# Decoder layer on one core: keys and values of the cross-attention made in the steps of the self-attention, and the stage between the attentions reordered by tile

## The edit

The 16 key tiles, 16 variance products and 20 value tiles of the context leave the middle stage. From step 26 of the self-attention on, over 88 steps, 52 of the steps get one of them: all its matmuls run at the end of the step, into the ring of score banks. VectorE adds the key bias and centres from there (ScalarE did it) and masks the values in one operation instead of two; the scaling by the inverse root and the remainder of the context go from VectorE to GpSimd. The weights of the output projection and the queries get buffers of their own, loaded and split within the self-attention, as are the first two batches of its output; inputs of the middle stage have a buffer for each batch. MID becomes a list of single tiles, in which a batch's transpositions stand between the next batch's rows. Loads for the cross-attention wait on other events.

```diff
-    y_hi = place(nc, "m_y_hi", [2, EC, S], 0, F32R)
-    y_lo = place(nc, "m_y_lo", [2, EC, S], 16 * KB, F32R)
-    a_raw = place(nc, "m_a_raw", [2, EC, S], 32 * KB)
...
+    y_hi = [place(nc, f"m_y_hi{n}", [EC, S], at_ * KB, F32R) for n, at_ in enumerate((156, 68, 22, 38))]
+    y_lo = [place(nc, f"m_y_lo{n}", [EC, S], at_ * KB, F32R) for n, at_ in enumerate((92, 76, 30, 46))]
+    a_raw = [place(nc, f"m_a_raw{n}", [EC, S], at_ * KB) for n, at_ in enumerate((92, 76, 30, 46))]
...
+        FIRST, SPAN = 26, 22
+        CONTEXT = [("k", 0), ("v", 0), ("kvar", 0), ("k", 1), ("v", 1), ("kvar", 1), ("k", 2), ("v", 2), ("kvar", 2),
+                   ("k", 3), ("v", 3), ("v", 4), ("kvar", 3)]
+        context = {FIRST + (i * SPAN) // len(CONTEXT): (m, i // len(CONTEXT), j)
+                   for i, (m, j) in enumerate(CONTEXT * B)}
+        context_step = {key: st for st, key in context.items()}
+        for st, key in context.items():
+            uses[st].append(key)
+        use_order = [key for keys in uses.values() for key in keys]
+        use_at = {key: i for i, key in enumerate(use_order)}
+        reads = [key for key in use_order if key[0] != "kvar"]
+        read_at = {key: i for i, key in enumerate(reads)}
+
+        squared_in = {context_step[key] + 1: key for key in context_step if key[0] == "k"}
+        normed_in = {context_step[key] + 2: key for key in context_step if key[0] == "kvar"}
+        split_in = {context_step[key] + 3: key for key in context_step if key[0] == "kvar"}
+        scaled_in = {context_step[key] + 1: key for key in context_step if key[0] == "kvar"}
+        c_split_in = {FIRST + SPAN * n - 2: n for n in range(B)}
...
-        MID = (("c", 0), ("k", 0), ("c", 1), ("a", 0), ("v", 0), ("wo", 0), ("kvar", 0), ("x1", 0), ("k", 1), ("a", 1),
-               ("turn", 0), ("kvar", 1), ("c", 2), ("q", 0), ("wo", 1), ("v", 1), ("qvar", 0), ("x1", 1), ("c", 3),
-               ("k", 2), ("a", 2), ("turn", 1), ("kvar", 2), ("wo", 2), ("q", 1), ("v", 2), ("qvar", 1), ("x1", 2),
-               ("k", 3), ("v", 3), ("a", 3), ("turn", 2), ("kvar", 3), ("wo", 3), ("x1", 3), ("q", 2), ("turn", 3),
-               ("qvar", 2), ("q", 3), ("qvar", 3))
...
+        MID = [("wo", 0, n) for n in range(TT)]
+        for batch in range(B):
+            turn = [("turn", batch, k) for k in range(EC)]
+            q = [("q", batch, j) for j in range(EC)]
+            var = [(m, batch - 1, j) for m in ("qvar", "norm") for j in range(EC)] if batch else []
+            if batch < B - 1:
+                rows = [("wo", batch + 1, n) for n in range(TT)]
+                MID += [("a", batch + 2, k) for k in range(EC) if batch < 2]
+                MID += rows[:1] + [("x1", batch, 0)] + rows[1:3] + turn + var[:EC] + rows[3:] + var[EC:] + q
+            else:
+                MID += turn + var[:EC] + q[:2] + var[EC:] + q[2:]
+            if batch == B - 2:
+                at = len(MID) - EC + 1
+                MID.insert(at, ("x1", B - 1, 0))
+        MID += [(m, B - 1, j) for m in ("qvar", "norm") for j in range(EC)]
...
+                def score_bank(key):
                     i = use_at[key]
                     if i >= NS:
-                        pe.wait_ge(scores_read, i - NS + 1)
-                    bank = ps_s[i % NS]
+                        former = use_order[i - NS]
+                        if former[0] == "kvar":
+                            pe.wait_ge(head_log, heads_at["k", *former[1:]] + 1)
+                        else:
+                            pe.wait_ge(scores_read, read_at[former] + 1)
+                    return ps_s[i % NS]
+
+                def of_context(key, half):
+                    m, batch, j = key
+                    if m == "kvar":
+                        if half:
+                            bank = score_bank(key)
+                            i = heads_at["k", batch, j]
+                            pe.wait_ge(heads_squared, i + 1)
+                            pe.matmul(bank[:, :], head_mean[:, :], head_squares(i), start=True, stop=True
+                                      ).then_inc(scores_ready, 1)
+                        return
+                    bank = ps_s[use_at[key] % NS] if half else score_bank(key)
+                    piece = lambda name, k: tuple(a[:, PIECES3.index((name, k)), :] for a in (w3_hi, w3_lo))
+                    if half == 0:
+                        pe.wait_ge(c_lo_done, CC * (batch + 1))
+                    if m == "k":
+                        cols = slice(j * P, (j + 1) * P)
+                        if batch == 0 and j == 0 and half == 0:
+                            pe.wait_ge(w3_lo_done, len(PIECES3))
+                        for name, a, z, k in ((("xwk", 0, MAIN, 0),), (("xwk", 0, MAIN, 1), ("xwk_dca", MAIN, S, 0),
+                                                                       ("xwk_dca", MAIN, S, 1)))[half]:
+                            mm = products_of_parts(pe, bank[:, a:z], tuple(w[:, cols] for w in piece(name, k)),
+                                                   (c_hi[:, k, a:z], c_lo[:, k, a:z]), k == 0, k == CC - 1)
+                    else:
+                        tile, name = (j, "xwv") if j < TT else (TT - 1, "xwv_dca")
+                        rows = slice(tile * P, (tile + 1) * P)
+                        mm = products_of_parts(pe, bank[:, :], (c_hi[:, half, rows], c_lo[:, half, rows]), piece(name, half),
+                                               half == 0, half == CC - 1)
+                    if half:
+                        mm.then_inc(scores_ready, 1)
+
+                def run(key):
+                    bank = score_bank(key)
...
+                    if st in context:
+                        for half in range(2):
+                            of_context(context[st], half)
...
+                    if st in squared_in:
+                        square(*squared_in[st])
+                    if st == FIRST:
+                        act.wait_ge(eps_set, 2)
+                    if st in context and context[st][0] == "kvar":
+                        i = use_at[context[st]]
+                        act.wait_ge(scores_ready, i + 1)
+                        inverse_root("k", ps_s[i % NS][:, :], *context[st][1:])
+                    if st in normed_in:
+                        apply_affine("k", *normed_in[st][1:])
+                    if st in c_split_in:
+                        split_c(c_split_in[st])
...
+                    if st in late:
+                        upper(*late[st])
...
+                def scale_head(m, batch, j):
+                    i = heads_at[m, batch, j]
+                    pool.wait_ge(scale_done, i + 1)
+                    pool.tensor_tensor(head_tile(i), head_tile(i), head_squares(i), ALU.mult).then_inc(scaled_done, 1)
...
+                    if st in c_split_in:
+                        batch = c_split_in[st]
+                        for k in range(CC):
+                            pool.wait_ge(c_hi_done, CC * batch + k + 1)
+                            pool.tensor_tensor(c_lo[:, k, :], c_raw[:, k, :], c_hi[:, k, :].bitcast(F32), ALU.subtract
+                                               ).then_inc(c_lo_done, 1)
+                    if st in scaled_in:
+                        scale_head("k", *scaled_in[st][1:])
+                    if st in split_in:
+                        lower_head("k", *split_in[st][1:])
+                    if c == TT - 1 and WO_FROM <= h < WO_FROM + EC:
+                        lower("wo", 0, h - WO_FROM)
+                    if st in late:
...
+                    if key[0] == "k":
+                        _, batch, j = key
+                        n = heads_at[key]
+                        former = former_head(CENTRED_AT, n)
+                        if former is not None:
+                            dve.wait_ge(head_lo, former + 1)
+                        tile = head_tile(n)
+                        dve.tensor_scalar(tile[:, 0:MAIN], bank[:, 0:MAIN], bias3[:, 1, j:j + 1], None, ALU.add)
+                        dve.tensor_scalar(tile[:, MAIN:S], bank[:, MAIN:S], bias3[:, 2, j:j + 1], None, ALU.add
+                                          ).then_inc(scores_read, 1)
+                    elif key[0] == "v":
+                        _, batch, j = key
+                        n = v_at[batch, j]
+                        if n >= 2:
+                            dve.wait_ge(cv_out[n % 2], DMA * (n // 2))
+                        row = v_raw[:, n % 2, :]
+                        if j < TT - 1:
+                            dve.tensor_tensor(row, bank[:, :], bv[:, 0, :], ALU.add).then_inc(scores_read, 1)
+                        else:
+                            side = j - TT + 1
+                            dve.scalar_tensor_tensor(row, bank[:, :], masks[:, side:side + 1], bv[:, 1 + side, :],
+                                                     ALU.mult, ALU.add).then_inc(scores_read, 1)
```

(117 more changed lines are left out.)

506 lines of the change are left out of this document (241 added, 265 removed).

## The computation

```python
def _L0_xattn_ref(x, y, ...):            # b = 4, s1 = 512, y: 4 x 512 x 256
    y_dca, y_main = y[:, -16:, :], y[:, :-16, :]
    kv_dca = (y_dca @ Wkv_dca + bkv_dca).reshape(b, 16, 2, H, HD)
    k_dca = _ln(kv_dca[:, :, 0], kn_dca_w, kn_dca_b)
    v_dca = kv_dca[:, :, 1]
    q = _ln((x @ Wq + bq).reshape(b, s1, H, HD), qn_w, qn_b)
    kv = concatenate([y_main @ Wk + bk, y_main @ Wv + bv], -1).reshape(b, s2, H, 2 * HD)
    k = _ln(kv[..., :HD], kn_w, kn_b)
    v = kv[..., HD:]
    ctx = _attn(q, k, v) + _attn(q, k_dca, v_dca)
    return ctx @ Wo + bo
# x = LN(x + self_attn(x) @ Wo); x = LN(x + xattn(x, ctx_1024)); x = LN(x + ffn(x))
```

## Baseline

| | us |
|---|---|
| median of three executions | 1481.84 (1474.11 to 1484.28) |
| profiled execution, its own time | 1486.76 |
| profiled execution, span of the trace | 1485.0 |
| busy in the span: TensorE (PE) | 1342.8 (90%) |
| busy in the span: VectorE (DVE) | 1012.5 (68%) |
| busy in the span: ScalarE (ACT) | 783.7 (53%) |
| busy in the span: GpSimd (POOL) | 690.7 (47%) |

### One profiled run, no edit

How to read it: one execution, slowest core, us unless ns; L and a number is a source line. 1 busy time by engine, 2 the same in 40 slices (tenths; PEclk the granted TensorE clock), 3 DMA queues, 4 the chain that set the end, 5 groups by cost and what they waited for, 6 DMA issues and landing times.

```text
span 1485.0 us, 20034 instructions
## 1 busy us (share of the span) xinstructions
PE 1342.8 (90%) x6891; PEld 779.3 (52%) x6891; DVE 1012.5 (68%) x1602; ACT 783.7 (53%) x1035; POOL 690.7 (47%) x345
## 2 busy tenths in 40 slices
PE   8989889888888888888999769999998989999996
PEld 6767433333333333336777645444442468888885
DVE  7666776777777778736575767788886685544343
ACT  4221455666666666655576365677775423232331
POOL 4333465676776757651121125566664736601011
PEclk9999988999999999999999887999999999999998
DMA  7464222223222222133554656779873337010100
GB/s 273 170 241 135 73 58 60 80 80 85 68 81 71 59 72 60 51 134 118 188 213 159 171 168 164 183 209 264 234 204 118 121 128 291 1 57 1 58 29 29
DMA packets 95277, 184.08 MB, mean 124 GB/s; under 512 B 15300, under 2 KB 17732, under 8 KB 94664
## 3 DMA queue, kind: packets, MB, share of 16 engines
q1 hardware_dynamic: 95176, 182.77, 39.1%
HBM read 113.24 MB, written 68.42 MB: 122 GB/s over the span
## 4 chain that ended last, share of the span: by engine, by line
PE 37%; issue 29%; DVE 13%; POOL 11%; ACT 6%; DMA 3%; SPq 0%; POOLq 0%; ACTq 0%; DVEq 0%
PE self_ps_o L1688 8%; PE self_ps_s L1640 6%; DVE self_neg_max L2098 6%; PE self_ps_t L91 5%; PE self_ps_s L91 4%; POOL cross_partial L841 4%; PE self_ps_t L1663 3%; PE self_ps_t L1673 2%; ACT self_probs L1856 2%; PE self_ps_t L1677 2%; PE self_ps_o L549 1%; POOL cross_out L848 1%; PE self_ps_o L91 1%; PE self_ps_s L520 1%; PE self_ps_t L1766 1%
## 5 line engine op out<-in xcount | busy, mean ns | idle before, releaser
L2098 DVE TENSOR_REDUCE self_neg_max<-self_ps_s 128x1 f32<-128x512 f32 x512 | 322.6, 682 | 117.5 <-PE self_ps_s L1640 117.5
L1856 ACT ACTIVATE self_probs<-self_ps_t 128x1024 f32<-128x1024 f32 x256 | 248.6, 1022 | 114.2 <-PE self_ps_t L1663 111.3
L2000 POOL TENSOR_TENSOR self_partial<-self_probs 128x1024 f32<-128x1024 f32 x64 | 156.8, 2469 | 160.4 <-ACT self_probs L1856 160.4
L1640 PE MATMUL self_ps_s<-self_k_stack,self_q_stack 48*128 48x512 f32 x512 | 176.7, 448 | 38.0 <-DVE self_neg_max L2098 31.0
L911 DVE TENSOR_REDUCE cross_minima<-self_ps_s 128x32 f32<-128x512 f32 x256 | 162.4, 680 | 23.5 <-PE self_ps_s L520 18.4
L1688 PE MATMUL self_ps_o<-self_probs,self_v 128*32 128x512 f32 x1024 | 143.4, 633 | 24.2 <-DVE self_first L2128 12.5
L2000 POOL TENSOR_TENSOR self_partial<-self_partial,self_probs 128x1024 f32<-128x1024 f32 x64 | 157.3, 2478 | 4.5 <-ACT self_probs L1856 3.3
L703 ACT ACTIVATE cross_probs<-self_ps_t 128x1024 f32<-128x1024 f32 x128 | 125.8, 1021 | 56.5 <-PE self_ps_t L543 54.9
L1640 PEld LDWEIGHTS self_ps_s<-self_k_stack,self_q_stack 48*128 48x128 f32 x512 | 77.8, 194 | 125.3 <-DVE self_neg_max L2098 114.6
L91 PE MATMUL self_ps_t<-f_y_hi,f_up_hi 128*128 128x512 f32 x352 | 137.4, 390 | 0.9 <-DVE f_y_lo L987 0.8
L91 PE MATMUL self_ps_t<-f_y_lo,f_up_hi 128*128 128x512 f32 x352 | 137.0, 389 | 0.0
(11 more groups left out here) (287 smaller groups left out, 2685.8 us busy)
## 6 DMA issues: line engine op xcount, KB each, us to landing
self_q_stack<-scratch_q SPq DMA_DIRECT2D x192, 64.0 KB, 2.2
self_k_stack<-scratch_k SPq DMA_DIRECT2D x192, 64.0 KB, 2.2
cross_q_stack<-scratch_cq SPq DMA_DIRECT2D x48, 256.0 KB, 4.9
cross_k_stack<-scratch_ck SPq DMA_DIRECT2D x48, 256.0 KB, 6.8
scratch_q<-parts SPq DMA_DIRECT2D x8, 1024.0 KB, 4.0
scratch_k<-parts SPq DMA_DIRECT2D x8, 1024.0 KB, 4.0
scratch_ck<-m_parts SPq DMA_DIRECT2D x16, 512.0 KB, 2.8
scratch_cq<-m_parts SPq DMA_DIRECT2D x16, 512.0 KB, 2.7
```

Source lines behind the costliest of these rows:

```text
L1640: pe.matmul(bank[:, :], q_stack[rows, h % SLOTS, pair, n * P:(n + 1) * P], k_stack[rows, h % SLOTS, pair, :], start=True, stop=True).then_ ...
L1856: act.activation(probs[:, st % PB, 2 * pair:2 * pair + 2, :], slot[:, :, :], ACT.Exp, scale=SCALE).then_inc(turn_read, 1)
L2000: pool.tensor_tensor(total, former if c == 1 else total, probs[:, st % PB, heads, :], ALU.add).then_inc(added, 1)
L2098: dve.tensor_reduce(neg_max[:, h % 2, col:col + 1], bank[:, :], AX_X, ALU.max, negate=True).then_inc(scores_read, 1)
```

## A guess before measuring

TensorE was taken to bound both touched stages. From 1481.8 us, minus 79 us in the middle, plus 52 us in the self-attention, came 1455 us; slightly better packing made it 1452 us, range 1418 to 1484 us eight times in ten.

## On the chip

Run time went up by 4.7%.

The kernel takes 1550.24 us (median of four, 1538.35 to 1556.21) against 1480.06 us (median of four, 1474.11 to 1484.28): a ratio of 1.0469 with a 95% interval of 1.0427 to 1.0511. It is 70 us slower, where 1452 us, 28 us faster, was forecast.

The account below looks back on a forecast made before the run.

Parts of the forecast that it names:

- the middle stage gives back 79 us: Middle stage, 229 us: loses all 74 us of moved TensorE work, finer order shortens waits a little, leaving about 150 us.
- the self-attention takes 74 us of TensorE work: Self-attention: gains 16 key tiles at 2.04 us, 16 variance products at 0.87 us and 20 value tiles at 1.36 us.
- The strongest way to the other side: Self-attention pays 74 us plus some 25 us, middle gives back only 70 us: 1511 us; chance of slower 0.17.
- 52 us were forecast: Self-attention: lengthening forecast as 74 us of added TensorE work minus 22 us absorbed in idle time.
- half of the idle time be absorbed: The 88 hosting self-attention steps: of some 45 us of TensorE idle time, 22 us would take in moved work.
- what TensorE lacks to 100%: Self-attention, TensorE 87% busy: the rest mostly waits for VectorE's score-ring reads, 31.0 of 38.0 us before those matmuls.
- the other engines catch up, so the next step waits less: Hosting self-attention steps: other engines catch up while a context tile is computed, the reason given for absorbing 22 us.
- stay under 90%: Self-attention: VectorE (78% busy) and GpSimd (69%) get added work but were expected to stay below 90% busy.

## Review

### Why the prediction was wrong

The sum had three terms: the middle stage gives back 79 us, the self-attention takes 74 us of TensorE work, and half of TensorE's idle time in the steps that host it, 22 us, covers part of that work. The strongest way to the other side was named as 1511 us, by the full 74 us and 25 us of waits; the time went further, to 1550 us. The self-attention is where it went: 143.7 us longer in the traces, where 52 us were forecast.

- **The amount of work moved, 74 us, was nearly right.** At full clock a key tile takes 2.10 us, a value tile 1.59 us and a variance product 1.06 us of TensorE, where 2.04, 1.36 and 0.87 us were assumed; that makes 82 us.
- **The step that failed: "half of the idle time be absorbed".** Nothing was absorbed. TensorE's idle time in the self-attention went up, from 64.5 to 85.2 us. At full clock a step with a key tile grew by 2.35 us (3.81 to 6.16 us), with a value tile by 1.82 us, with a variance by 1.33 us: each by the tile's own time and about 0.25 us more. Over 16, 20 and 16 such steps, and 0.18 us for each of 37 steps between them, this is 102 us. The prediction took what TensorE lacks to 100% mostly for waits on VectorE's reads of the score ring. These were 26.1 us of the 64.5 us in the self-attention; 24.2 us more were waits for VectorE to read the output of the products. The argument "the other engines catch up, so the next step waits less" does not hold for the ring of three score banks: of TensorE's waits for VectorE's score reads in the 88 steps that host the tiles, all 19.7 us before the change and 21.9 of 27.0 us after it stand ahead of the fourth score of a step, whose bank still holds an earlier score of that same step. An engine that has caught up still has that read ahead of it. VectorE itself idled 81.1 us waiting for context tiles. With 50 us of the matmuls left out, steps at full clock shrank by nearly what was left out (1.62 of 1.7 us a key tile, 0.99 of 1.13 us a value tile). With the tiles moved ahead of the products with the values, they did cover 14 us of waits there, but idle time fell only to 78.9 us and the kernel took 1529 us, so the place in the step is not the reason for most of it.
- **A cost that was put at nothing: the new work of the other engines.** The prediction said only that VectorE and GpSimd "stay under 90%". With their work and ScalarE's on these tiles cut to 16 of 512 columns, steps with a key tile stayed at 6.16 us, but the self-attention became 23.9 us shorter and the kernel took 1516 us; time at half clock fell by 17 us and the steps between the tiles from 4.09 to 3.87 us. The new reads also hold back old work: in one step VectorE waited 2.16 us for a key tile while self_diff (its combination of two outputs), whose inputs were ready, stood behind that read in its order; self_diff then took 1.67 us, and TensorE waited 1.69 us for a score bank.
- **A term that was missing: the clock.** The prediction priced all matmuls at full clock. Time at half clock in the self-attention rose from 48 to 119 us. In the 89 steps from the first tile on, 58 us more at half clock go with 25 us that the steps at full clock do not account for, 0.44 us for each. The executions agree roughly: the change had spans of 1536.4 and 1554.2 us at a mean granted clock of 0.943 and 0.932, which gives (1 - 0.932) x 2 x 1554.2 - (1 - 0.943) x 2 x 1536.4 = 36 us more at half clock for 18 us; the kernel before had 1472.5 us at 0.971 and 1489.5 us at 0.957, so 43 us more for 17 us. By 0.4 to 0.5 us for each, the 71 us cost an estimated 28 to 36 us. And 128 additional score matmuls, issued just before a wait, made the changed kernel faster by the medians, 1532 instead of 1550 us, while the same addition to the kernel before changed nothing (ratio 1.0011, 0.9990 to 1.0032). The Trainium skill, page "TensorE: Matmul & The Clock Gate", section "A second HAM failure mode: psum-queue depth-cycling", describes a kernel that cycles through its PSUM banks and whose short idles between groups of matmuls make the clock go up and down. The trace agrees: the clock fell 21 times in the self-attention (8 times before the change), one of them within the wait of 1.69 us that begins at 446.26 us, and the products with values behind it took 1.93 us instead of 1.06 us.
- **The middle stage gave back more, 100.5 us for 79 us.** This term was mis-sized. Its busy time fell by 203.5 - 124.4 = 79 us, and its idle time from 31.2 to 9.8 us, in the order by single tiles and with weights and inputs loaded earlier; the prediction kept most of these waits. No run separates the order from the loads.
- **The end of the self-attention was left out.** Of the 143.7 us, 11 us lie behind the steps that host tiles. There ScalarE, in its program order, waited for a load of its new work for the middle stage, and TensorE for ScalarE's exponentials.
- **The start of the cross-attention was left out.** It costs 10 us. TensorE's idle time in its first 68 us rose from 1.3 to 13.5 us. The loads of the third and fourth key stack stand behind the last stores of the queries in the queue of SyncE and now lie bare at the end of a shorter middle stage (8.74 us). Just before, TensorE waited 7.14 us for VectorE's reads of the scores, which stand behind VectorE's last work on the queries.

The last two points in the profile of the change, first the end of the self-attention (timelines of ScalarE and TensorE):

```profile
762.50 0.63 ACT L2002 ACTIVATE m_y_hi<-m_a_raw 128x512 fp32r<-128x512 f32 x1 [6.00 <-DMA m_a_raw<-scratch_attn]
...
764.10 0.79 PE L1819 MATMUL self_ps_t<-self_q_stack,self_k_stack 50*128 50x512 f32 x2 [4.26 <-ACT self_probs L2049]
```

Then the start of the cross-attention:

```profile
933.58 5.03 SPq L1574 DMA_DIRECT2D scratch_cq<-m_parts  x4
...
940.60 1.38 SPq L322 DMA_DIRECT2D cross_k_stack<-scratch_ck  x3
...
948.52 1.19 PE L520 MATMUL self_ps_s<-cross_k_stack,cross_q_stack 96*128 96x512 f32 x2 [8.74 <-DMA cross_k_stack<-scratch_ck]
```

The main cause of the slowdown: TensorE work of 82 us at full clock (74 us by the forecast), moved into steps that could not overlap it, cost 143.7 us there, and saved 100.5 us in the stage that it left. Of the 143.7 us, 127.5 us lie in the 89 steps from the first tile on: 82 us are the tiles at full clock, 20 us are what the steps grew beyond that, and about 25 us go with half clock; the new work of the other engines has a part in the last two. The other 16 us are 5 us ahead of these steps and 11 us behind them. That the matmuls run in series is shown by the run with fewer of them, in steps at full clock. That the clock takes part is read from the traces, and the runs with added matmuls support it; its price is an estimate. What exactly lets the clock fall is not settled: with fewer matmuls in the context tiles the self-attention spent longer at half clock (205 us, with the same 15 waits of 1 us or more), with more matmuls in the waits less (99 us, with 7 such waits).

### What to carry to other kernels

Idle time of a bounding engine can take in moved work only if the wait is for something that goes on meanwhile; where it is for a read of what the same step has just made, the work is paid in full, so look at what ends the wait and when its cause was issued. An engine that runs in program order can hold ready work behind a wait for the moved piece (here self_diff behind a key tile, exponentials behind a load), so look at what stands behind each new wait. When work is moved into a loop with short waits, price it at both clock levels and compare the granted clock by stage, not by kernel: here a saving of 100 us in a dense stage did not pay for the same work in a loop that takes turns. After a stage is shortened, look at what it had hidden, here loads behind stores in one queue.

### What the runs showed of the hardware

Fewer matmuls in the context tiles made the clock worse: at 0.84 instead of 0.91 in the self-attention, the 50 us of matmuls left out gave 13 us by the traces and 24 us by the medians. In the other direction, 128 matmuls of work that nobody reads came with a median 18 us below the 1550 us without them (the ranges overlap by 4 us). Four executions of one program differed by 18 us in step with their granted clock (0.943 to 0.932).

VectorE's self_diff, the same operation on 128x512 in both kernels, took 886 ns before and 1405 ns in the change (means in the self-attention). The traces show what goes with it: self_diff and self_out, which has the same form, took 0.74 to 0.75 us each time that no GpSimd instruction ran beside them (12 times in the two kernels), and 0.78 to 2.36 us when GpSimd was busy all the while. Why some of those took 0.86 us and others 2.36 us is open, and no run took GpSimd's work away by itself.
